# Self-attention in two chunks of keys with a running maximum, and head scores in row halves

### What is the reference?

```python
def mha(q_in, k_in, v_in, qw, qb, kw, kb, vw, vb, ow, ob):
    Q = (q_in @ qw + qb).reshape(Bq, Lq, H, DH)      # H = 16, DH = 16
    K = (k_in @ kw + kb).reshape(Bq, Lk, H, DH)      # Lk = 1024
    V = (v_in @ vw + vb).reshape(Bq, Lk, H, DH)
    scores = jnp.einsum('bqhd,bkhd->bhqk', Q, K) / np.sqrt(DH).astype(np.float32)
    attn = jax.nn.softmax(scores, axis=-1)
    out = jnp.einsum('bhqk,bkhd->bqhd', attn, V).reshape(Bq, Lq, D)
    return out @ ow + ob
...
xn = ada_ln(x, t_emb, ln1_g, ln1_b, aff1_w, aff1_b)
x = x + mha(xn, xn, xn, sa_qw, ...)
x = x + mha(x, u, u, ca_qw, ...)
```

### What does the change do?

- Keys and queries are stacked with four partitions a dimension (three parts and a row of zeros), so one head fills partitions 0 to 63 and the other 64 to 127. One score job is now two products of 63 rows, one for each half of the array, into the two banks of a slot; VectorE takes the maxima of both in one instruction. 32 jobs in place of 64 products.
- Self-attention goes by 8 rounds: (chunk of keys, group of heads). The first round of a group uses the maximum of chunk 0, the second the joined one; the first result is scaled by exp(first minus joined maximum) on GpSimd ("fade"), then added. There are 8 turns of maxima and 8 of results, before 4 and 4.
- Eight score jobs run ahead of the weights. The values of chunk 1, the context's keys and values and the joint weights move from ahead of the steps into them.
- Two slots of two banks serve the scores and all other jobs in turn; the weights have three banks.
- The keys and queries of chunk 0 are projected before the first block's output of chunk 1.
- GpSimd clears the stacked keys and queries; four filler products on PE go.

```diff
-J_BANKS, T_BANKS, PV_BANK = (2, 3, 1), (4, 5, 6, 7), 0
+SLOTS, W_BANKS, PV_BANK = ((0, 1), (6, 7)), (2, 3, 4), 5
+AHEAD = 8
...
+        JOBS = [("scores", 0), ("scores", 1), ("scores", 2), ("scores", 3), ("turn", 1), ("maxima", 0), ("keys", 1)]
+        JOBS += [("scores", u) for u in range(UNITS // 2, AHEAD)]
...
             turn_rows(0, ROWS_BANKS[0])
-            for k in range(2):
-                project_out(1, 2 * k)
...
             for o in range(DB):
-                project(w_sa[:, 1], 0, o, k_full[0])
+                project(w_sa[:, 1], 0, o, KEY_BANKS[0][o], k_full[0])
+            pe.wait_ge(out_taken[1], DB)
             modulation_rows(3)
+            for k in range(2):
+                project_out(1, 2 * k)
...
-                nc.tensor.matmul(job_bank(("scores", u)), qm[0:MAX_ROW, g, hp, s, i * P:(i + 1) * P],
-                                 ka[0:MAX_ROW, 2 * g + s, h * CH:(h + 1) * CH], start=True,
-                                 stop=True).then_inc(sa_job_full, 1)
+                for e in range(2):
+                    rows = slice(e * HALF, e * HALF + MAX_ROW)
+                    last = nc.tensor.matmul(ps[:, job_banks(("scores", u))[e], :], qm[rows, g, e, s, i * P:(i + 1) * P],
+                                            ka[rows, DB * g + s, c * CH:(c + 1) * CH], start=True, stop=True)
+                last.then_inc(sa_job_full, 1)
...
+            sa_scores(0)
+            for i in range(2, QB):
+                values(0, i)
+            pe.wait_ge(x1_ready[1], 2)
+            sa_scores(1)
+            sa_scores(2)
+            sa_scores(3)
+            free_slot(("turn", 1))
+            pe.wait_ge(xh_ready[1], 2)
+            turn_rows(1, ROWS_BANKS[1])
+            sa_turn_maxima(0)
+            free_slot(("keys", 1))
+            for o in range(DB):
+                project(w_sa[:, 1], 1, o, KEY_BANKS[1][o], k_full[1])
+            for u in range(QB, AHEAD):
+                sa_scores(u)
...
+            for step in range(STEPS):
+                for s in range(DB):
+                    sa_weights(step, s)
+                if step + AHEAD < len(UNIT):
+                    sa_scores(step + AHEAD)
+                if step in VALUE_STEPS:
+                    ...
+                if step in CONTEXT_STEPS:
+                    ...
+                if step == JOINT_STEP:
+                    ...
+                if step > LAG and step % ATTENDED == ATTENDED - 1:
+                    for earlier in range(step - LAG - 1, step - LAG - 1 + ATTENDED):
+                        sa_attend(earlier)
+                if (step + AHEAD) % QB == 0 and (step + AHEAD) // QB <= ROUNDS:
+                    sa_turn_maxima((step + AHEAD) // QB - 1)
+                if step % QB == QB - 1 and step >= 2 * QB - 1:
+                    r = step // QB - 1
...
+                    sa_turn_out(r)
...
-                nc.vector.tensor_reduce(negmax_half[:, h, g, n:n + 1], job_bank(("scores", u)),
+                nc.vector.tensor_reduce(negmax_half[:, c, g, at:UNITS:DB * OB], ps[:, first:first + 2, :],
                                         AX.X, ALU.max, negate=True).then_inc(sa_job_taken, 1)
...
+            chunk_spreads(1, 1)
+            sa_maximum(0)
+            chunk_centre(1, 1)
+            sa_maximum(1)
+            sa_maximum(2)
+            modulation(3)
+            sa_maximum(3)
+            for o in range(DB):
+                low_parts(1, o, KEY_BANKS[1][o], "L1_xcond_sa_kb", k_high[1], k_low[1])
+            for u in range(QB, AHEAD):
+                sa_maximum(u)
```

More of the change, by code:

```diff
@@ L246, in build @@
[L246 to L251, removed]
+        ROUND = [(c, g) for c in range(NC) for g in range(NG)]
+        UNIT = [(r, s, i) for r in range(ROUNDS) for s in range(DB) for i in range(OB)]
@@ new lines, in build @@
+        JOBS = [("scores", 0), ("scores", 1), ("scores", 2), ("scores", 3), ("turn", 1), ("maxima", 0), ("keys", 1)]
+        JOBS += [("scores", u) for u in range(UNITS // 2, AHEAD)]
+        for step in range(STEPS):
+            if step + AHEAD < len(UNIT):
+                JOBS.append(("scores", step + AHEAD))
+            if step in VALUE_STEPS:
+                JOBS.append(("values", VALUE_STEPS.index(step)))
+            if step in CONTEXT_STEPS:
+                JOBS.append(("context", CONTEXT_STEPS.index(step)))
+            if step == JOINT_STEP:
+                JOBS.append(("joint", 0))
@@ L265, in build @@
[L265 to L271, removed]
+        LAST_OUTS = [("out", r) for r in range(ROUNDS - 3, ROUNDS)]
@@ new lines, in build, with job_banks @@
+        TAKEN = {job: j for j, job in enumerate([job for job in JOBS if job[0] in ("scores", "rows", "out")] + LAST_OUTS)}
+        OUT_BANKS = {("out", ROUNDS - 3): SLOTS[0][0], ("out", ROUNDS - 2): SLOTS[0][0], ("out", ROUNDS - 1): W_BANKS[2]}
+        def job_banks(job):
+            return SLOTS[JOB[job] % len(SLOTS)]
+        CTX_KEY_BANK = (6, job_banks(("context", 0))[0])
+        CTX_VALUE_BANK = (7, job_banks(("context", 1))[0])
+        KEY_BANKS = (W_BANKS[0:2], job_banks(("keys", 1)))
@@ new lines, in build, with weights_bank, out_bank @@
+        SA_VALUE_BANKS = (W_BANKS[0:2], [job_banks(("values", k))[0] for k in range(2)])
+        ROWS_BANKS = (SLOTS[0], job_banks(("turn", 1)))
+        JOINT_BANK = job_banks(("joint", 0))[0]
+        LAST_JOB = TAKEN["scores", len(UNIT) - 1]
+        def weights_bank(n):
+            return W_BANKS[n % len(W_BANKS)]
+        def out_bank(r):
+            job = ("out", r)
+            return ps[:, OUT_BANKS[job] if job in OUT_BANKS else job_banks(job)[0], :]
+        TURNED_BANK = SLOTS[0][1]
@@ L411, in _ @@
                 add_rows("L0_xcond_bp", c * QB, QB, xb_ready[c])
+            for n in range(NP):
+                nc.gpsimd.memset(ka[:, n].bitcast(F32), 0.0).then_inc(fills_made, 1)
+            for g in range(NG):
+                nc.gpsimd.memset(qm[:, g].bitcast(F32).rearrange("p e s n -> p (e s n)"), 0.0).then_inc(fills_made, 1)
             pool.wait_ge(ss_row_full, 2)
@@ L693, in _, with free_slot @@
             for o in range(DB):
-                project(w_sa[:, 1], 0, o, k_full[0])
-            pe.wait_ge(xh_ready[1], 2)
-            turn_rows(1)
+                project(w_sa[:, 1], 0, o, KEY_BANKS[0][o], k_full[0])
+            pe.wait_ge(out_taken[1], DB)
             modulation_rows(3)
-            pe.wait_ge(sq_low, DB)
-            values(0, 0)
+            for k in range(2):
+                project_out(1, 2 * k)
             modulation_turn(3)
-            def next_job(job):
-                if JOB[job] >= len(J_BANKS):
-                    pe.wait_ge(sa_job_taken, JOB[job] - len(J_BANKS) + 1)
+            def free_slot(job):
+                if JOB[job] < len(SLOTS):
+                    return
+                kind, n = before = JOBS[JOB[job] - len(SLOTS)]
+                if before in TAKEN:
+                    pe.wait_ge(sa_job_taken, TAKEN[before] + 1)
+                if kind == "turn":
+                    pe.wait_ge(xT_ready[1], 2 * DB)
+                if kind == "maxima":
+                    pe.wait_ge(sa_max_taken, n + 1)
+                if kind == "keys":
+                    pe.wait_ge(k_low[1], DB)
+                if kind == "values":
+                    pe.wait_ge(v_taken[1], n + 1)
+                if before == ("context", 0):
+                    pe.wait_ge(ktx_step, 4)
+                if before == ("context", 1):
+                    pe.wait_ge(vtx_step, 2)
+                if kind == "joint":
+                    pe.wait_ge(joint_ready, 1)
@@ new lines, in sa_scores, with sa_turn_maxima @@
+                for e in range(2):
+                    rows = slice(e * HALF, e * HALF + MAX_ROW)
+                    last = nc.tensor.matmul(ps[:, job_banks(("scores", u))[e], :], qm[rows, g, e, s, i * P:(i + 1) * P],
+                                            ka[rows, DB * g + s, c * CH:(c + 1) * CH], start=True, stop=True)
+                last.then_inc(sa_job_full, 1)
+            def sa_turn_maxima(r):
+                c, g = ROUND[r]
+                free_slot(("maxima", r))
+                if c == 0:
+                    pe.wait_ge(sa_job_taken, TAKEN["scores", (r + 1) * QB - 1] + 1)
+                    src = negmax_half[:, 0, g]
+                else:
+                    pe.wait_ge(sa_max_joined, g + 1)
+                    src = negmax_g[:, g]
+                nc.tensor.transpose(ps[0:UNITS, job_banks(("maxima", r))[0], 0:P], src.bitcast(F32),
+                                    ident).then_inc(sa_max_full, 1)
@@ new lines, in sa_weights @@
+            def sa_weights(step, s):
+                r, kb = step // QB, step % QB
+                c, g = ROUND[r]
+                n = step * DB + s
+                if kb == 0 and s == 0:
+                    pe.wait_ge(sa_max_in[r % 2], 16 * (r // 2 + 1))
+                if n >= len(W_BANKS):
+                    pe.wait_ge(sa_exp_done, n - len(W_BANKS) + 1)
+                at = c * CH + kb * P
```

(97 more changed lines are left out.)

473 lines of the change are left out of this document (205 added, 268 removed).

### What does the profiler show before the change?

The page is one execution under the profiler, slowest core; times in us unless marked ns, Lnnn a source line. Parts: engine busy times, 40 slices in busy tenths (PEclk is TensorE's granted clock), DMA queues, the critical chain, the costliest instruction groups (busy, mean ns, idle before and its releaser), DMA issues.

```text
span 177.5 us, 3378 instructions; the slowest of 8 cores (172.6 to 177.5 us)
## 1 busy us (share of the span) xinstructions
PE 162.7 (92%) x1349; PEld 109.1 (61%) x1349; DVE 108.2 (61%) x254; ACT 80.8 (46%) x168; POOL 37.0 (21%) x53
## 2 busy tenths in 40 slices
PE   6668989898999999899999999999899985899994
PEld 2234465486876876468874555655455573478993
DVE  1841998366338478297989878797620144492780
ACT  6003423572372328122346576675688532602820
POOL 1220359400002011027781010000420190014000
PEclk9999999999999999999999999999999999699999
DMA  6799992000000002889949245000000000000001
GB/s 75 249 320 311 287 325 111 0 4 4 0 0 4 2 0 61 177 199 213 197 95 268 69 99 227 6 1 0 0 5 0 0 6 2 4 0 0 0 4 59
DMA packets 5536, 15.00 MB, mean 84 GB/s; under 512 B 1072, under 2 KB 1680, under 8 KB 5008
## 3 DMA queue, kind: packets, MB, share of 16 engines
q1 hardware_dynamic: 5152, 12.61, 26.6%
q0 software_dynamic: 288, 2.10, 3.7%
q10 hardware_dynamic: 80, 0.07, 0.5%
HBM read 9.74 MB, written 0.26 MB: 56 GB/s over the span
## 4 chain that ended last, share of the span: by engine, by line
PE 76%; DVE 11%; DMA 5%; ACT 4%; issue 2%; SPq 0%; DVEq 0%; ACTq 0%
PE ps L715 8%; PE ps L739 8%; PE ps L729 8%; PE ps L504 7%; DMA w_ada<-in_w_ada 5%; PE ps L577 4%; PE ps L967 4%; PE ps L586 4%; PE ps L977 3%; DVE negmax_half L1177 3%; PE ps L567 2%; PE ps L550 2%; PE ps L558 2%; PE ps L763 2%; PE ps L594 2%
## 5 line engine op out<-in xcount | busy, mean ns | idle before, releaser
L1177 DVE TENSOR_REDUCE negmax_half<-ps 128x1 f32<-128x512 f32 x64 | 40.3, 684 | 9.2 <-PE ps L715 9.0
L1437 ACT ACTIVATE probs<-ps 128x512 f32<-128x512 f32 x64 | 33.3, 603 | 14.8 <-PE ps L729 14.4
L715 PE MATMUL ps<-ka,qm 96*128 96x512 f32 x64 | 24.5, 447 | 0.8 <-issue 0.7
L729 PE MATMUL ps<-qm,ka 97*128 97x512 f32 x64 | 21.4, 421 | 0.0
L739 PE MATMUL ps<-probs,w_ada 128*32 128x256 f32 x256 | 17.1, 385 | 0.0
L715 PEld LDWEIGHTS ps<-ka,qm 96*128 96x128 f32 x64 | 12.0, 188 | 7.5 <-DVE negmax_half L1177 3.8
L350 POOL TENSOR_TENSOR rstd<-spread,minus_half 128x4 f32<-128x4 f32 (+1 forms) x6 | 5.2, 867 | 48.5 <-DVE spread L1020 34.4
L729 PEld LDWEIGHTS ps<-qm,ka 97*128 97x128 f32 x64 | 10.7, 189 | 4.8 <-issue 2.8
L1315 ACT ACTIVATE qkT<-ps,small 128x512 fp32r<-128x512 f32 x8 | 5.5, 686 | 13.7 <-PE ps L504 13.7
L739 PEld LDWEIGHTS ps<-probs,w_ada 128*32 128x32 f32 x256 | 6.7, 109 | 7.3 <-ACT probs L1437 3.2
L1325 ACT ACTIVATE probs<-ps 128x512 f32<-128x512 f32 x16 | 8.3, 602 | 5.3 <-PE ps L542 5.3
(11 more groups left out here) (172 smaller groups left out, 280.0 us busy)
## 6 DMA issues: line engine op xcount, KB each, us to landing
ka<-qkT SPq DMA_DIRECT2D x24, 128.0 KB, 2.4
w_ada<-in_w_ada SPq DMA_DIRECT2D x4, 512.0 KB, 10.8
qm<-probs SPq DMA_DIRECT2D x12, 128.0 KB, 2.5
x_tok<-in_x SPq DMA_DIRECT2D x2, 512.0 KB, 8.4
w_sa<-in_w_sa SPq DMA_DIRECT2D x1, 1024.0 KB, 17.1
w_ca<-in_w_ca SPq DMA_DIRECT2D x1, 1024.0 KB, 19.6
xT<-in_w POOLq DMA_DIRECT2D x1, 1024.0 KB, 7.1
xh<-in_w POOLq DMA_DIRECT2D x1, 1024.0 KB, 5.8
```

The source lines that it names most:

```text
L715: nc.tensor.matmul(job_bank(("scores", u)), qm[0:MAX_ROW, g, hp, s, i * P:(i + 1) * P], ka[0:MAX_ROW, 2 * g + s, h * CH:(h + 1) * CH], sta ...
L729: nc.tensor.matmul(ps[:, T_BANKS[u % len(T_BANKS)], :].rearrange("p (e n) -> p e n", e=2), ka[0:MAX_ROW + 1, 2 * g + s, kb * P:(kb + 1) * ...
L1177: nc.vector.tensor_reduce(negmax_half[:, h, g, n:n + 1], job_bank(("scores", u)), AX.X, ALU.max, negate=True).then_inc(sa_job_taken, 1)
L1437: nc.scalar.activation(to, ps[:, T_BANKS[u % len(T_BANKS)], :], ACT.Exp, scale=SCALE).then_inc(sa_exp_done, 1)
```

### What were the times without the change?

| what | value |
|---|---|
| median of 3 runs | 179.31 us (178.99 to 179.51) |
| profiled execution, its time | 179.29 us |
| its span, slowest core | 177.5 us |
| PE busy | 162.7 us, 92% |
| VectorE busy | 108.2 us, 61% |
| ScalarE busy | 80.8 us, 46% |
| GpSimd busy | 37.0 us, 21% |
| 60 to 80 us | PE 19.34 of 20 us busy, DVE 12.70, ACT 8.22 |
| 80 to 130 us | PE 49.1 of 50 us busy, DVE 40.9, ACT 28.6 |
| chunk 1 of block one projected (L577) | on the chain at 60.06 us, for 3.70 us |
| one projection of 512 keys (L504, four instructions) | 1.72 us on the chain |
| values of two 128-row blocks (L586, eight instructions) | 1.73 us on the chain |
| a 128x512 copy out of PSUM by ACT (L1336) | 595 ns |
| two turned 128x128 blocks (L748) | 0.37 us on the chain |
| the turn of the maxima (L722) | 0.27 us on the chain |
| last attend step on the chain | 140.31 us, for 1.00 us |

### Faster or slower?

Change in run time: +17.9%.

The changed kernel takes 211.2 us against 179.2: the ratio is 1.1785 (95% interval 1.175 to 1.182), 32 us slower.

A forecast was written before the change was run, and what follows sets the result against it. TensorE was taken to bound the kernel where the change acts. First weights near 88 us (before 91.46) and steps of 54 us (before 50) put the last attend 1 us later, near 142.5 us: 180.4 us, range 175 to 185.

The forecast's parts named there:

- Steps of 54 us, from durations alone: First weights to last attend: weights 15, scores 7, attends 16, moved work 7, turns/queries 6, product changes 3; before 50 us.
- TensorE's work over the whole kernel fall by 3 to 4 us: Whole kernel: paired scores save 5 us, fillers 1 us; added turns of maxima and results cost 2.6 us.
- TensorE bounds the stretch, with 7 us of gaps before, 5 of them waits for VectorE, most of which could go: From 58 to 141 us the chain lies on TensorE but for these gaps; VectorE's reduces take 2 to 5 us less.
- The 1216 ns forecast for a reduce: VectorE's score maxima: 64 reduces of 684 ns become 32 of 1216 ns, 2 to 5 us less.
- About 7 us of work moved into the steps: The steps now also hold the values, context and joint weights, about 7 us.
- First weights near 88 us: Start of the steps: first weights come near 88 us, before at 91.46 us.
- The serial piece: Before the first step: chunk 1's rows near 76 us, slot at 78, then turn, modulation, key projection (3.4 us), four more maxima.
- A pair in row halves takes 0.3 us and saves 5 us: Score products: 64 of some 0.23 us become 32 overlapping pairs of about 0.3 us, saving 5 us.
- The strongest other side: Scores 1 to 7 and projections interleave without serial gaps, steps begin near 83 us, kernel ends at 174 us; faster: 0.37.

### Why was the prediction wrong?

The forecast was 180.4 us (175 to 185), slower with a chance of 0.50; measured were 211.2 against 179.2 us. **The main cause lies between the first and the last weights of self-attention: 73.5 us instead of 47.1. Some 7 us of that went with a fallen clock and with multiplications held up by GpSimd. With both repaired, by filler products ahead of the steps and by the sum of two rounds written back to PSUM, the stretch still took 66.2 us and the kernel 199.9: TensorE was busy in it for 12 us more, with moved work above all, and idled 7 us more, half of that for VectorE's score reduces.**

- *Steps of 54 us, from durations alone.* This is the step that failed. From the first weights to the end of the last attend step the sum gave 54 us, against 50 before; with both repairs it is 69.0 us, 60.9 of them busy and 8.1 idle (before 49.9, 49.0 and 0.9). The sum had nothing for idle time, and TensorE's own terms came out 7 us short. Of these, counted from the start of one group of products to the start of the next, the weights took 22.7 us and not 15 (before 17.2), the scores 11.0 and not 7, the attends 16.1 and the moved work 7.5, as forecast, and the rest 4.2 and not 9. Nor did TensorE's work over the whole kernel fall by 3 to 4 us: with both repairs it is busy for 175.7 us, some 4 of them fillers, against 162.7.
- *What TensorE waited for.* VectorE's reduces of 1.23 us: TensorE idled 3.8 us for them, before not at all. With the reduces halved it idled 0.2 us for them, and the kernel took 4.8 us less. That two slots in place of three banks bring these waits is read from the chain, where one whole reduce stands in each round; the number of slots was not varied. The turn of the maxima at another place in the ring changed nothing (210.8 us): the wait came back at another job. The weights' own 5 us more go in part with ScalarE: the weight loads waited 4.0 us for its exponentials, before 0.8, with three weight banks in place of four. That was not tried alone. The row halves are not the cause, as the median weight product takes 477 ns with them and 476 with plain products over all rows.
- *TensorE bounds the stretch, with 7 us of gaps before, 5 of them waits for VectorE, most of which could go.* The chain before passes through VectorE for 5 us, but TensorE worked beside it: it idled 0.9 us in the whole stretch. So there was next to nothing to gain, and with VectorE's 32 longer reduces its waits grew. The 1216 ns forecast for a reduce were right (1224).
- *About 7 us of work moved into the steps.* Counted rightly, but its counterpart was not seen: the place it came from gives nothing back. First weights came at 91.4 us before and at 91.2 us with this work gone and the clock held, since there the kernel waits in a row for DMA issues, statistics, reduces and projections, while TensorE idles. With the values of chunk 1 put back there, the start stayed at 91.4 us and the kernel took 3.7 us less. With the context put back too and the reduces halved the steps lost 10.0 us, but their start came 3.8 us later.
- *First weights near 88 us.* They came at 92.7. The serial piece was described rightly and undersized: the turn of chunk 1 came at 79.6 us and not at 78. And a cost absent from the prediction came on top: TensorE idled 3.1 of 8 us before 80 us and its granted clock fell to half, so the keys of chunk 1 took 6.2 instead of 3.4 us and the first steps ran at half speed up to 104 us. Fifteen filler products in the gaps kept the clock up and took 6.6 us off the kernel, 1.5 to 2 of them ahead of the first weights.
- *A pair in row halves takes 0.3 us and saves 5 us.* Wrong in size: 0.43 us in the chain, since it stands alone between products over all rows. At full clock it is worth 0.07 us a pair, 2 us in all; and with plain products over all rows in its place the kernel was 5.5 us faster, as the clock then held by itself.
- *Nothing changes behind the steps.* That was not said but assumed. The two rounds' sum now lies in SBUF, and the multiplications that read it stood still while GpSimd split weights: 1.64 and 3.21 us a pair in place of 0.36. With the sum written back to PSUM the kernel took 6.1 us less, 4.1 of it the multiplications.
- *The strongest other side* was taken to be the faster one. It should have been the slower one: the range summed busy time and had no room for waits in a ring of two.

How the 32 us divide: 11 us are the clock and the multiplications (with both repairs, 199.9 us). Of the other 21, 6 us went with halved reduces and with values and context ahead together (193.6 us). The last 14.5 us were not isolated by a run. In the trace of that kernel TensorE is still busy 6 us longer in the steps than in the kernel before, 6 more for the 64 weight products and 2 for the joint weights against 3 less for the scores, and idles 3 us longer; the first weights come 3.6 us later, and what follows the last ones takes 2 us longer.

### What carries over to other kernels?

Adding up the durations of the busiest engine is a floor, not a forecast, when a change takes buffers away: draw for each job which slot it gets, which engine frees it and when, over one whole round, and put the longest such wait into the sum. Take idle time from the windows of the bounding engine and not from the chain: in the steps of this kernel the chain held 11 us of reduces, and TensorE idled 3.8 us for them. Work moved out of a stretch shortens it only if the stretch is bound by that engine; here it was bound by a serial chain, and work there had been free. A lone pair of products in row halves between full products is worth little, so count a packed product by its place among the others.

### What did the runs show of the hardware?

- The clock did not depend on idle time alone: with score products of 63 rows TensorE was busy 4.92 of 8 us from 72 to 80 us, and the granted clock read 0.66 in the next 10 us; with the same products over all 128 rows it was busy 4.67 of 8 us on one core, and the clock read 0.96. Why was not isolated.
- VectorE's two-operand multiplications out of SBUF, 0.22 us each, took up to 3.07 us beside a GpSimd instruction, and 0.22 us with one operand in PSUM.
